# Layer 2's experts in fixed rooms of ten tiles, as products of two-part operands

## What was changed

Each of layer 2's experts has a room of exactly ten tiles, 1280 places, so the tile number alone gives the expert; pairs above the capacity get no place, and places left empty point to one of 1280 dummy rows. The places are now worked out after the bit search. The experts' weights are no longer turned beside the routing but in the expert stage, one expert ahead. There all values come in two f32r parts, high and low, and a product is three instructions; the first product has the weights as the stationary operand and the tokens of two tiles (256 columns) as the moving one, so the hidden values come out turned. A scatter waits for earlier ones only at the first tile of an expert. GpSimd's copies of a column of the tables are gone. Layer 3's experts keep their code.

```diff
-SLOT_TILES = 2 * TOK // P + E
-SLOTS = SLOT_TILES * P
+ROOM = CAP // P
+SLOT_TILES = {2: E * ROOM, 3: 2 * TOK // P + E}
+DUMMY_ROWS = {2: ROOM * P, 3: P}
...
+        "c_dummy2": (TOK + np.arange(P)[:, None] + np.arange(SLOT_TILES[2])[None, :] % ROOM * P).astype(np.float32),
+        "c_dummy3": np.ascontiguousarray(np.broadcast_to(
+            np.arange(TOK, TOK + P, dtype=np.float32)[:, None], (P, SLOT_TILES[3]))),
...
                     pe.wait_ge(z_in, 1)
                     shared.turn_weights(pe)
-                    count_pairs()
                     shared.up(pe, 0, True)
                     shared.round(pe, 0, 0, True, lambda slot: count_over(slot))
                     shared.round(pe, 1, 1, True, lambda slot: count_over(8 + slot))
                     shared.round(pe, 2, 0, False, lambda slot: count_over(16 + slot))
                     shared.round(pe, 3, 1, False, lambda slot: count_over(24 + slot))
                     count_level()
-                    for b in range(4, B - 1):
+                    shared.up(pe, 5, False)
+                    count_pairs()
+                    shared.down(pe, 4, 0, False, lambda slot: None)
+                    for b in range(5, B - 1):
                         def place_one(slot):
-                            t = (b - 4) * 8 + slot
+                            t = (b - 5) * 8 + slot
                             place(t, t % 2, t == 0, False)
                         shared.round(pe, b, b % 2, False, place_one)
 
-                    def place_two(slot):
-                        for t in (24 + 2 * slot, 25 + 2 * slot):
+                    def place_four(slot):
+                        for t in range(16 + 4 * slot, 20 + 4 * slot):
                             place(t, t % 2, False, t == NT - 1)
-                    shared.down(pe, B - 1, 1, False, place_two)
+                    shared.down(pe, B - 1, 1, False, place_four)
...
-                dve.tensor_copy(chosen16[:, :, :], chosen[:, :, :]).then_inc(counts_asked, 1)
+                if layer == 3:
+                    dve.tensor_copy(chosen16[:, :, :], chosen[:, :, :]).then_inc(counts_asked, 1)
...
+                    else:
+
+                        did(dve.tensor_scalar(small[:, 3, :], expert_no[:, :], float(CAP), None, ALU.mult))
...
+                        did(dve.scalar_tensor_tensor(key[:, :, :], chosen[:, :, :], -float(NOWHERE), key[:, :, :],
+                                                     ALU.mult, ALU.add))
+                        wait()
+                        did(dve.tensor_scalar(key[:, :, :], key[:, :, :], float(NOWHERE), None, ALU.add))
...
+                if layer == 3:
+                    place_pairs()
...
+                    did(dve.tensor_tensor(chosen[:, :, :], chosen[:, :, :], over[:, :, :].rearrange(
+                        "p e t -> p t e"), ALU.mult))
+                    wait()
+                    dve.tensor_copy(chosen16[:, :, :], chosen[:, :, :]).then_inc(counts_asked, 1)
+                    place_pairs()
...
-        for e in range(2):
-            load(e, fc1[e], fc2[e])
+        for h in range(2):
+            load(h, sh1[h], sh2[h])
         sp.dma_start(self.b2[:, :], dram["L2_ffn_sh2_b"].partition_broadcast(P)).then_inc(self.b_in, 16)
         with net.nc.allow_non_contiguous_dma(reason="bias columns"):
             sp.dma_start(self.b1[:, :], dram["L2_ffn_sh1_b"].rearrange("(j p) -> p j", p=P)
                          ).then_inc(self.b_in, 16)
-        with sp.Fori(1, E // 2) as i:
-            for p in range(2):
-                e = i * 2 + p
-                sp.wait_ge(self.turned, e * 2 - 2)
-                net.go_on(sp)
-                load(p, fc1[ds(e, 1)].rearrange("e p j c -> p (e j) c"),
-                     fc2[ds(e, 1)].rearrange("e p k h -> p (e k) h"))
-        for h in range(2):
-            sp.wait_ge(self.turned, (E + h) * 2 - 2)
-            load(h, sh1[h], sh2[h])
...
-        with pe.Fori(1, E // 2 + 1) as i:
-            for p in range(2):
-                turn(i * 2 + p, p, False, False)
-        pe.wait_ge(self.w_copied, (E + 2) * 2)
+        pe.wait_ge(self.w_copied, 4)
...
-        with act.Fori(0, E // 2) as i:
-            for p in range(2):
-                e = i * 2 + p
-                copy_weights(e, self.w1[:, :, ds(e, 1), :].rearrange("p k e h -> p k (e h)"),
-                             self.w2[:, ds(e, 1), :, :].rearrange("p e j c -> p (e j) c"), p)
         for h in range(2):
-            copy_weights(E + h, self.sh1[:, :, h * 4 * P:(h + 1) * 4 * P], self.sh2[:, h * 4:(h + 1) * 4, :], h)
+            copy_weights(h, self.sh1[:, :, h * 4 * P:(h + 1) * 4 * P], self.sh2[:, h * 4:(h + 1) * 4, :], h)
...
+def roomy_experts(net, rows, total, tables):
+    nc = net.nc
+    tag = "L2_experts"
+    FF, FC = 512, 4
+    TILES = E * ROOM
+    CH = 2
+    W = CH * P
+    PER = ROOM // CH
+    N_CH = E * PER
+    RING = 8
+    GIVEN = 4
+    with ExitStack() as ctx:
+        sb = lambda name, shape, dt=F32: net.sb(f"{tag}_{name}", shape, dt, ctx)
+        sem = lambda name: net.sem(f"{tag}_{name}")
+        def pair(name, shape):
+            return tuple(sb(f"{name}_{part}", shape, F32R) for part in ("high", "low"))
+        up_in = [sb(f"up_in{j}", [P, FC, C]) for j in range(2)]
+        down_in = [sb(f"down_in{j}", [P, KC, FF]) for j in range(2)]
+        w1 = [pair(f"w1_{j}", [P, KC, FF]) for j in range(2)]
+        w2 = [pair(f"w2_{j}", [P, FC, C]) for j in range(2)]
+        token = [sb(f"token{j}", [P, C]) for j in range(RING)]
+        xT = [pair(f"xT{j}", [P, KC, W]) for j in range(2)]
+        full = [sb(f"full{j}", [P, FC, W]) for j in range(2)]
+        hT = [pair(f"hT{j}", [P, FC, W]) for j in range(2)]
+        biased = [sb(f"biased{j}", [P, CH, C]) for j in range(2)]
+        result = [sb(f"result{j}", [P, C]) for j in range(GIVEN)]
...
+        ps_w = net.ps(f"{tag}_ps_w", [P, 512], F32, ctx)
+        ps_x = net.ps(f"{tag}_ps_x", [P, KC, W], F32, ctx)
+        ps_h = [net.ps(f"{tag}_ps_h{j}", [P, FC, W], F32, ctx) for j in range(2)]
+        ps_y = [net.ps(f"{tag}_ps_y{j}", [P, CH, C], F32, ctx) for j in range(2)]
...
+        def split_of(e, q):
+            p = e % 2
+            if q < KC:
+                return [part[:, q, :] for part in w1[p]]
+            at = 2 * (q - KC)
+            return [part[:, at:at + 2, :].rearrange("p j c -> p (j c)") for part in w2[p]]
+        with nc.Block() as block:
+            @block.sync
+            def _(sp):
+                fc1 = net.dram["L2_ffn_fc1_w"].rearrange("e (j p) c -> e p j c", p=P)
+                fc2 = net.dram["L2_ffn_fc2_w"].rearrange("e (k p) h -> e p k h", p=P)
+                def load(e):
+                    sp.dma_start(up_in[e % 2][:, :, :], fc1[e]).then_inc(raw_in[e % 2], 16)
+                    sp.dma_start(down_in[e % 2][:, :, :], fc2[e]).then_inc(raw_in[e % 2], 16)
+                load(0)
+                for e in range(E):
+                    with nc.allow_non_contiguous_dma(reason="bias columns"):
+                        sp.dma_start(b1[:, e, :], net.dram["L2_ffn_fc1_b"][e].rearrange("(j p) -> p j", p=P)
+                                     ).then_inc(b_in, 16)
+                    sp.dma_start(b2[:, e, :], net.dram["L2_ffn_fc2_b"][e].partition_broadcast(P)).then_inc(b_in, 16)
+                sp.dma_start(total[0:TOK, :].rearrange("(u p) c -> p u c", p=P), net.x[:, :, :]
+                             ).then_inc(total_stored, 16)
+                load(1)
+                sp.wait_ge(zeroed, 1)
+                sp.dma_start(total[TOK:TOK + ROOM * P, :].rearrange("(u p) c -> p u c", p=P), zero[:, :, :]
+                             ).then_inc(total_stored, 16)
+                for e in range(2, E):
+                    sp.wait_ge(w_turned, 4 * (e - 1))
+                    load(e)
+                sp.wait_ge(total_stored, 32)
+            @block.gpsimd
+            def _(pool):
+                def gather(t):
+                    if t >= RING:
+                        pool.wait_ge(x_turned, (t - RING) // CH + 1)
+                    pool.indirect_dma_start(out=token[t % RING][:, :], out_offset=None, in_=rows,
+                                            in_offset=bass.IndirectOffsetOnAxis(ap=tables.take[:, t:t + 1], axis=0)
+                                            ).then_inc(gathered[t % RING], 16)
+                def scatter(t):
+                    pool.wait_ge(y_done, t + 1)
+                    if t % ROOM == 0 and t:
+                        for j in range(GIVEN):
+                            pool.wait_ge(added[j], 16 * len(range(j, t, GIVEN)))
+                    pool.indirect_dma_start(out=total, out_offset=bass.IndirectOffsetOnAxis(
+                        ap=tables.give[:, t:t + 1], axis=0), in_=result[t % GIVEN][:, :], in_offset=None,
+                        compute_op=ALU.add).then_inc(added[t % GIVEN], 16)
+                for t in range(RING):
+                    gather(t)
+                pool.wait_ge(total_stored, 32)
```

(247 more changed lines are left out.)

95 lines of the change are left out of this document (41 added, 54 removed).

## The computation

```python
def layer2_ffn(x):                       # x: 4096 tokens x 256, normalised
    N, K, E = 4096, 2, 8
    s = sigmoid(x @ proj_w.T + proj_b) + expert_bias
    probs = softmax(log(clip(s, 1e-12)))
    topk_w, topk_idx = top_k(probs, K)   # two experts for each token
    topk_w = topk_w / topk_w.sum(-1)
    cap = 1280                           # ceil(N*K/E * 1.25)
    wmat = where(pair's expert == e, pair_w, -inf)
    kept_w, kept_pair = top_k(wmat, cap) # each expert keeps its 1280 heaviest pairs
    xe = x[kept_tok]
    h = gelu(einsum('ecd,ehd->ech', xe, fc1_w) + fc1_b)       # 256 -> 512
    oe = einsum('ech,edh->ecd', h, fc2_w) + fc2_b             # 512 -> 256
    y = zeros(N, 256).at[kept_tok].add(oe * kept_w)
    shared = gelu(x @ sh1_w.T + sh1_b) @ sh2_w.T + sh2_b      # 256 -> 1024 -> 256
    return shared + y

x = conv0(x); x = conv1(x)
t = tokens(x)
t = t + attention2(ln(t)); t = t + layer2_ffn(ln(t))
t = t + attention3(ln(t)); t = t + layer3_ffn(ln(t))          # 8 experts, 256 -> 1024 -> 256, no capacity
```

## The kernel as it stood

| | |
|---|---|
| Time, median of 3 | 2767.9 us (2763.2 to 2771.61) |
| Span of the profiled execution | 2760.6 us, 47079 instructions |
| Busy | TensorE 86%, VectorE 51%, ScalarE 36%, GpSimd 28% |
| Layer 2, weights turned: 796 to 847.4 | TensorE 34.7, VectorE 26.2, ScalarE 23.2, GpSimd 19.6 us busy |
| Layer 2, shared expert: 847.4 to 1101.5 | TensorE 242.7, VectorE 101.5, ScalarE 53.3, GpSimd 19.9 us busy |
| Layer 2, experts' start: 1101.5 to 1125 | TensorE 14.4, DMA engines 87% busy |
| Layer 2, 72 tiles: 1125 to 1497.8 | TensorE 316.8, VectorE 128.1, ScalarE 79.8, GpSimd 209.7 us busy; DMA engines 30% |
| One ScalarE pass | 128x128 0.37 us (layer 2's experts), 128x512 to f32r 0.60 us (the convolutions) |

### Its profile

How to read it: one execution, slowest core, us unless ns; L and a number is a source line. 1 busy time by engine, 2 the same in 40 slices (tenths; PEclk the granted TensorE clock), 3 DMA queues, 4 the chain that set the end, 5 groups by cost and what they waited for, 6 DMA issues and landing times. The chain is left out here.

```text
span 2760.6 us, 47079 instructions
## 1 busy us (share of the span) xinstructions
PE 2370.4 (86%) x12708; PEld 1486.2 (54%) x12709; DVE 1415.2 (51%) x3185; ACT 988.1 (36%) x2015; POOL 785.9 (28%) x996
## 2 busy tenths in 40 slices
PE   6979659999868999788885685999974799999998
PEld 5757424444545667455553332444453567667665
DVE  3868558888463433233332566888836422222222
ACT  3433445666533211122221232666631122222222
POOL 1323002222120001455554251222200233333332
PEclk9989779999979999899998786999986999999999
DMA  3000051112041000433333222211108421211211
GB/s 108 0 1 0 11 141 46 52 52 56 2 161 59 0 1 1 118 51 49 49 49 67 71 57 72 58 52 51 44 1 307 98 33 32 34 32 33 32 33 27
DMA packets 132041, 147.81 MB, mean 54 GB/s; under 512 B 32344, under 2 KB 116224, under 8 KB 131584
## 3 DMA queue, kind: packets, MB, share of 16 engines
q1 hardware_dynamic: 104320, 109.10, 13.6%
q0 software_dynamic: 27648, 37.77, 8.5%
HBM read 94.64 MB, written 51.64 MB: 53 GB/s over the span
## 5 line engine op out<-in xcount | busy, mean ns | idle before, releaser
L2308 ACT ACTIVATE L_experts_hiddenT<-L_experts_ps_t,L_experts_b 128x128 f32<-128x128 f32 x864 | 238.4, 377 | 803.3 <-PE L_experts_ps_t L2268 803.3
L1246 ACT ACTIVATE L_attn_probs<-L_attn_ps_t 128x512 f32<-128x512 f32 x640 | 374.7, 598 | 246.7 <-PE L_attn_ps_t L1170 241.8
L2277 PE MATMUL L_experts_ps_y<-L_moe_w,L_experts_hiddenT 128*128 x1728 | 407.6, 386 | 30.8 <-issue 26.7
L2258 PE MATMUL L_experts_ps_h<-L_moe_w,L_experts_tokenT 128*128 x864 | 399.0, 598 | 1.6 <-issue 1.5
L2277 PEld LDWEIGHTS L_experts_ps_y<-L_moe_w,L_experts_hiddenT 128*128 128x128 f32 x1728 | 319.2, 191 | 85.8 <-issue 47.6
L1153 PE MATMUL L_attn_ps_m<-L_attn_k,L_attn_q 96*128 96x512 bf16 (+3 forms) x1024 | 283.3, 316 | 52.3 <-DMA L_attn_k<-L_k_parts 45.6
L2327 DVE COPY L_experts_hidden<-L_experts_ps_h 128x512 f32<-128x512 f32 (+1 forms) x144 | 137.9, 958 | 329.0 <-PE L_experts_ps_h L2258 329.0
L1116 POOL TENSOR_SCALAR_AFFINE_SELECT L_attn_probs<-L_attn_probs 128x512 f32<-128x512 f32 x256 | 153.3, 635 | 468.9 <-ACT L_attn_probs L1246 468.9
L1170 PE MATMUL L_attn_ps_t<-L_attn_q,L_attn_k 98*128 98x512 bf16 (+3 forms) x1024 | 244.8, 301 | 2.8 <-ACT L_attn_probs L1246 2.3
L1153 PEld LDWEIGHTS L_attn_ps_m<-L_attn_k,L_attn_q 96*128 96x128 bf16 x1024 | 101.8, 99 | 258.2 <-issue 89.2
L2258 PEld LDWEIGHTS L_experts_ps_h<-L_moe_w,L_experts_tokenT 128*128 128x128 f32 x864 | 154.5, 192 | 142.9 <-issue 142.9
(11 more groups left out here) (365 smaller groups left out, 3689.7 us busy)
## 6 DMA issues: line engine op xcount, KB each, us to landing
L_q_parts<-L_qkv_parts SPq DMA_DIRECT2D x64, 192.0 KB, 2.7
L_attn_q<-L_q_parts SPq DMA_DIRECT2D x64, 192.0 KB
L_attn_q<-L_q_parts SPq DMA_DIRECT2D x64, 128.0 KB
L_moe_rows<-L_moe_ln_normed SPq DMA_DIRECT2D x16, 512.0 KB, 3.0
L_shared_active<-L_ffn_fc_w SPq DMA_DIRECT2D x16, 512.0 KB, 4.8
L_moe_w<-L_ffn_w SPq DMA_DIRECT2D x2, 4096.0 KB, 18.3
L_moe_w<-L_ffn_w SPq DMA_DIRECT2D x8, 1024.0 KB, 10.7
load_ring<-x SPq DMA_DIRECT2D x8, 512.0 KB, 4.1
```

Of the source, the lines that this page charges most:

```text
L1246: act.activation(probs[j % 2][:, place[unit], :], ps_t[:, n % 2, :], ACT.Exp, scale=scale).then_inc(exped, 1)
L2258: last = pe.matmul(ps_h[:, n, :], tokenT[j % 2][:, k, :], w1[:, k, ds(e, 1), n * 512:(n + 1) * 512], start=k == 0, stop=k == KC - 1)
L2277: last = pe.matmul(ps_y[j % 2][:, 0:C], hiddenT[:, c, :], w2[:, ds(e, 1), c, :], start=c == 0, stop=c == FC - 1)
L2308: last = act.activation(hiddenT[:, c, :], ps_t[:, c, :], func, bias=b1[:, ds(e, 1), c])
```

## On the chip

The edit saved 5.1% of the run time.

The changed kernel takes 2627.7 us (median of four, 2622.55 to 2635.59) where the kernel before took 2769.8 us beside it (2763.2 to 2777.46): a ratio of 0.949, 95% interval 0.9463 to 0.9518, 142 us less. The forecast was 2650 us, in a range from 2615 to 2705.

A forecast was written before the change was run, and what follows sets the result against it. GpSimd was taken to pace layer 2's experts before, TensorE after (6.3 us of work a pair, 6.7 with waits). 2767.9 - 105 + 5 - 24 = 2644, called 2650 us for partly exposed dispatch; 8 in 10 between 2615 and 2705.

The forecast's parts named there:

- GpSimd sets the pace before: Layer 2's expert stage before the change: GpSimd's copies, gather, scatter, dispatch and waits take 5.2 us for each of 72 tiles.
- The pace after, 6.7 us for a pair of tiles: Layer 2's expert stage after: TensorE needs 6.3 us for a pair of tiles, with some waits 6.7 us.
- 0.115 us for an f32r product of 256 columns: TensorE in the expert stage: one-pass products of 256 columns start about 0.115 us apart, so 48 take 5.5 us.
- The doubt about GpSimd's dispatch: GpSimd needs 5.2 us a pair, or 8.4 if 0.8 us ahead of each indirect transfer stays exposed; 2644 became 2650.
- turning the first expert's weights in the open costs 5 us: Start of layer 2's expert stage: turning the first expert's weights, not overlapped, adds 5 us.
- 105 us off: Layer 2's expert tiles: 40 pairs at 6.7 us take 268 us instead of 373, 105 us less.
- 31 us from an earlier start less a wait for VectorE: Layer 2's routing: the shared expert starts earlier, held back by VectorE's bit search beginning near 832, not 857; some 31 us off.
- sixteen placements in the last product give back about 7 us: Layer 2's routing: sixteen rather than eight placements in the last product cost about 7 us, leaving 24 us of gain.
- The feared kernel: Expert stage: ScalarE-VectorE-product chain and GpSimd's transfers not overlapped, 11 us a pair, 440 in all, ending about 2815 us; slower 0.04.

## Afterwards

### Why the prediction was right, and which of its steps missed

The forecast was 2650 us with a range from 2615 to 2705; measured were 2627.7 us (ratio 0.949, 0.9463 to 0.9518).

**The main cause.** The gain comes mostly from the experts' stage, 103 us in the traces, with 32 more from the routing. In the experts' stage GpSimd no longer waits for each scatter (the adding of a tile's results into DRAM by index) to land before the next. With that single wait put back into the changed kernel it took 2750.6 us, 123 us more, where the whole change had gained 142: scatters then stood 4.62 us apart in the median, while a tile takes 3.2 us without the wait. Fixed rooms make its removal possible: within an expert's ten tiles no token stands twice, so the scatters need no order, and the tile number alone says where an expert ends.

The 123 us are what the wait costs in the changed kernel, not what its removal would have brought in the kernel before. That was not tried; two of its neighbouring tiles can belong to two experts and hold the same token, and their additions would race. Its own trace puts only 8.9 of 102.5 us of idle time ahead of the scatters down to landings, because a copy and a gather stood between two scatters and covered most of the 3.8 us:

```profile
1305.61 1.60 POOL L2221 DMA_INDIRECT L_moe_total<-L_experts_result,L_experts_give  x1 [1.72 <-DVE L_experts_result L2337]
...
1310.33 1.60 POOL L2221 DMA_INDIRECT L_moe_total<-L_experts_result,L_experts_give  x1 [0.90 <-POOL L_experts_give L2214]
```

Here, with no wait for a result or a landing, a scatter follows another after 4.7 us, in a mean pace of 5.29. Landing and own sequence were limits that lay close together, below 5 us, so that the parts of the change needed each other is the likely reading, but no run took them one by one in the kernel before.

**"GpSimd sets the pace before" held in part.** With half of TensorE's products left out of layer 2's tiles the old kernel became 14 us faster, not the 124 that TensorE as the pace would give. TensorE's work was not the pace. But 14 us is more than nothing. The step gave GpSimd 5.2 us a tile, its copies, transfers, dispatch and waits together; of the 5.29 measured from scatter to scatter, 4.7 are its own sequence and some 0.6 waiting for results and landings. GpSimd's sequence, the way from a gathered tile through TensorE to its result, and the landing of the scatter all took about as long.

**The pace after, 6.7 us for a pair of tiles, held.** Measured were 6.54 us (32.70 us for five pairs). The step under it, 0.115 us for an f32r product of 256 columns, read between 0.23 us at 512 and 0.11 at 128, came to 0.12; 48 of them are 5.76 us, and 0.78 is left for turning tokens and weights, where 0.8 was forecast. TensorE is the limit, as forecast: with each product as one float32 product the kernel took 2672.0 us, 44 more, and a pair 7.70 us. The Trainium skill, in FP8 and Floating Point Precision, section TensorE Precision Notes, says that true FP32 takes four passes through the array. The trace agrees: (7.70 - 0.78) / 16 = 0.43 us for a product of 256 columns, where an estimate from these four passes, at half of the 0.23 us that a one-pass product of 512 columns takes, is 0.46.

**The doubt about GpSimd's dispatch was larger than it had to be.** The forecast allowed 5.2 to 8.4 us of GpSimd for a pair and added 6 us to the sum for it. It is 6.4 us: 0.3 us ahead of each transfer and not 0.8. That lies so close under TensorE that a kernel with only one of three product instructions, two thirds of the work gone, took 2620.1 us, 8 less and hardly told from the noise. GpSimd's missing copies of table columns count for little of the gain: with them put back the kernel took 2650.0 us, 22 more, where 155 had been expected from their cost before.

**The start of the experts' stage was mis-sized.** The step "turning the first expert's weights in the open costs 5 us" failed: up to the first scatter the stage takes 45.0 us in place of 23.9, 21.1 more. TensorE begins to turn 7 us into the stage, when the weights have landed, and the turning takes 8.5 us. It then waits 10.75 us for the second expert's weights, whose load is behind the 4 MB store of the running total. The granted clock of the stretch is 0.60 of 2.4 GHz, and behind that wait f32r products of 256 columns start 0.21 us apart and not 0.12. No run took these apart. The step next to it missed the other way. "105 us off" for the tiles counted all 40 pairs at 6.7 us, 268 in all; first to last scatter is 252.2 us, 6 of the difference from the pace of 6.54 and the rest, as far as the traces tell, work that was done before the first scatter. So this part fell by 123.5 us. Together with 0.6 us at the end this is 103.0, where the two steps gave 100: their errors cancelled, and that the stage's total came so close is luck.

**The routing gave 32 us, not 24.** The first step, 31 us from an earlier start less a wait for VectorE, held: TensorE starts the shared expert at 811.2 and not at 847.6 us, 36.4 earlier, and waits 4.85 us for VectorE's search, which begins at 832.9 where 832 was forecast, so 31.5. With the eight experts' weights turned there again, the kernel took 2656.1 us, 28 more, and the stage ended 33.8 us later. The step "sixteen placements in the last product give back about 7 us" was mis-sized. From the shared expert's first product to the last placement it was 249.8 us (847.6 to 1097.4) and is 256.8 (811.2 to 1068.0), 7.0 more, and 4.85 of it is the wait for the search; 2.2 is left, and even that is not the placements' own. One VectorE step ahead of the last placement, 0.33 us elsewhere, takes 2.47 beside a GpSimd addition. In the kernel before, that addition fell on a copy behind the last placement, which took 2.36 us, where the same line takes 0.20 in layer 3:

```profile
1097.75 2.34 POOL L2132 TENSOR_TENSOR x_tokens<-L_shared_part,x_tokens 128x1024 f32 x1 [14.73 <-ACT L_shared_part L2097]
1097.78 2.36 DVE L1941 COPY L_moe_weight<-L_route_table 128x72 f32<-128x72 f32 x1
```

and in the changed kernel:

```profile
1063.58 2.62 POOL L2145 TENSOR_TENSOR x_tokens<-L_shared_part,x_tokens 128x1024 f32 x1 [22.47 <-ACT L_shared_part L2115]
1063.91 2.47 DVE L1961 TENSOR_TENSOR L_route_hits<-L_route_constants_lane,L_route_high 128x160 f32<-128x160 f32 x1
...
1068.38 0.20 DVE L1978 COPY L_moe_weight<-L_route_table 128x80 f32<-128x80 f32 x1
```

The last steps on the tables so became 2.4 us shorter (4.6 to 2.2): the delay moved, it was not saved. The sixteen placements themselves cost next to nothing.

**The sum.** Of the 22 us between 2650 and 2627.7, by the traces 8 are the routing, 6 the allowance for dispatch, 3 the experts and 5 layer 3, whose code is the same and whose part is chance. The feared kernel in which ScalarE's and VectorE's passes aren't hidden did not come about: TensorE stands still for 4 us of 252.

### What to carry to other kernels

Ask which wait guards against a real conflict, and change the layout of the data until it isn't needed. Fixed rooms per expert cost 80 tiles in place of 72, and pay because their scatters may overlap: with each scatter waiting for the one before again, the stage took 429.9 us, more than the 408.4 of the kernel before. When several limits lie within some per cent of each other, undoing one part can show a cost close to the whole gain while doing one alone may show nothing (which no run tried here), so price each part in the changed kernel and take the next floor (here GpSimd's 6.4 under TensorE's 6.54 us) before shortening the first. And look at what the first stores and loads of a stage queue behind: this one lost 21 us at its start. And a row's length is not always its work: one VectorE step beside a GpSimd addition showed 2.47 us in place of 0.33.

### What the runs showed of the hardware

An indirect scatter, which adds 128 rows of 1 KB into DRAM by index, costs GpSimd 1.60 us and lands 3.9 us after its issue; in the changed kernel a second one starts 1.9 us after the first, while that is in flight, and the landing still takes 3.9 us in the median. The Trainium skill, in DMA: Bandwidth & Descriptors, section Anatomy of one DMA - SWDGE (gpsimd) path, puts about 2 us of a transfer down to fixed cost, most of it the receipt of the write; the trace shows 2.3 us between the end of GpSimd's part and the landing, which agrees; for a gather before the change it is 1.8 us (2.8 less 1.0).

A GpSimd copy of one column shows 0.19 us where it stands alone and 0.75 to 0.81 us behind a scatter, where it begins 1.05 us into the scatter's row. The longer row is mostly overlap. Summing rows of GpSimd, as the expectation for the copies did, counts it twice.

A VectorE step that took 0.33 us elsewhere took 2.47 us beside a GpSimd addition of 2.62 us, and a VectorE copy 2.36 us beside one of 2.34 us, where the same copy took 0.20 us in layer 3 of that kernel.

TensorE's granted clock was lower where it had been waiting. With the scatter's wait put back it was 0.88 of 2.4 GHz from 1150 to 1350 (busy for 160 of 200 us), with one product instruction of three 0.76 from 1150 to 1340 (122 of 190), and 1.00 in the steady part of the changed kernel (248 of 252). In the second of these the lower clock cost nothing that shows, as GpSimd set the pace. In the kernel before with half of the products left out it was 0.84, against 0.98, and TensorE's busy time in the tiles fell only from 317 to 248 us.
